# Decay, K, V and R projected in four column tiles, with new engine orders

### What is the reference?

```python
xxx = jnp.tanh((xn + sx * maa_x) @ maa_w1).reshape(b, l, 5, 1, 32)
xxx = jnp.matmul(xxx, maa_w2).reshape(b, l, 5, E)
x5 = xn[:, :, None] + sx[:, :, None] * (maa_stack + xxx)
w = jnp.exp(-jnp.exp(time_decay + jnp.tanh(x5[:, :, 1] @ decay_w1) @ decay_w2))
r = (x5[:, :, 3] @ Wr.T).reshape(b, l, H, S)
k = (x5[:, :, 0] @ Wk.T).reshape(b, l, H, S)
v = (x5[:, :, 2] @ Wv.T).reshape(b, l, H, S)
g = jax.nn.silu(x5[:, :, 4] @ Wg.T)

def step(s, rkvw):
    r_t, k_t, v_t, w_t = rkvw
    a = k_t[:, :, :, None] * v_t[:, :, None, :]
    out = jnp.einsum('bhk,bhkd->bhd', r_t, u * a + s)
    return (a + w_t[:, :, :, None] * s, out)
...
x = x + att * g @ Wo.T
```

### What does the change do?

Decay, K, V and R are computed with 32 columns of the weight held fixed and the 128 tokens of one sequence moving. The four sequences go to the four column tiles of TensorE (`tile_position=(0, 32 b)`), each of which writes 32 partitions of PA; eight such steps k fill the eight rows. The result lies in the recurrence's layout. `turn` on VectorE is gone; ScalarE copies K, V and R out of PA in halves, and takes the first exponential of the decay from PA in halves. Tokens keep the order (sequence, time) in the mixed inputs. The order strings of all four engines are replaced by other strings, found by a search six times as long.

```diff
@@ -103,31 +103,31 @@
 ORDER = {
...
 }
@@ -299,10 +299,6 @@
         m_h = [X5[i][:].rearrange("p h b t -> p (h b t)").rearrange("p (m n) -> p m n", m=4)[:, k] for i in range(2) for k in range(4)]
         halves_xt = XT[:].rearrange("p h n -> p (h n)")[:, 0:512].rearrange("p (h n) -> p h n", h=HALF)
 
-        def blocks(buf):
-
-            return buf.rearrange("p h b t -> p h (b t)").rearrange("p h (a b t) -> p h a b t", a=TB, b=NB)
-
         def bias_rows(k):
             return bias3[:, k]
 
@@ -457,24 +453,8 @@
                     elif use > 3:
                         dve.wait_ge(sem["r_proj"], u.at("r_proj", 2 * (use - 3)))
 
-                    split = lambda ap: ap.rearrange("p b (a t) -> p a b t", a=TB)
-                    for h in range(HALF):
-                        v.tensor_tensor(blocks(X5[use % 2][:])[:, h], split(pa4(h)), split(XN[:, h, :, 1:T + 1]), ALU.add)\
-                            .then_inc(sem["r_mixed"], 1)
-
-                def turn(u, n, dst):
-
-                    to = dst.rearrange("p k (a t) -> p a k t", a=TB)
-                    of = PA[:].rearrange("p (a k h) -> p a k h", a=TB, h=32)
-                    for k in range(2):
-                        if n == 0:
-                            dve.wait_ge(sem["r_decay"], u.at("r_decay", k + 1))
-                        else:
-                            dve.wait_ge(sem["r_proj"], u.at("r_proj", 2 * (n - 1) + k + 1))
-                        if k:
-                            yield
-                        two = slice(TB // 2 * k, TB // 2 * (k + 1))
-                        v.transpose(to[:, two], of[:, two]).then_inc(sem["r_turned"], 1)
+                    for h in range(HALF):
+                        v.tensor_tensor(X5[use % 2][:, h], pa4(h), XN[:, h, :, 1:T + 1], ALU.add).then_inc(sem["r_mixed"], 1)
 
                 def centre_values(u):
 
@@ -550,27 +530,11 @@
                     yield
                     yield from mix_low_rank(u, 0)
                     yield
-                    if u.index >= 2:
-                        dve.wait_ge(sem["r_yg"], u.at("r_yg", -2))
-                    yield from turn(u, 0, Gt[u.index % 2][:].rearrange("p h b t -> p (h b) t"))
-                    yield
                     yield from mix_low_rank(u, 1)
                     yield
-                    if u.prior:
-                        dve.wait_ge(sem["r_out"], u.at("r_out", 0))
-                    yield from turn(u, 1, K_[:])
-                    yield
                     yield from mix_low_rank(u, 2)
                     yield
-                    if u.prior:
-                        dve.wait_ge(sem["r_y"], u.at("r_y", 0))
-                    yield from turn(u, 2, V_[:])
-                    yield
                     yield from mix_low_rank(u, 3)
-                    yield
-                    if u.prior:
-                        dve.wait_ge(sem["r_rs"], u.at("r_rs", 0))
-                    yield from turn(u, 3, R_[:])
                     yield
                     yield from mix_low_rank(u, 4)
                     yield
@@ -632,7 +596,7 @@
                         dve.wait_ge(sem["r_yn"], u.at("r_yn", h + 1))
                         v.tensor_tensor(YG[:, h].rearrange("p b (a t) -> p a b t", a=TB),
                                         GN[:, h].rearrange("p (a b t) -> p a b t", a=TB, b=NB),
-                                        blocks(Gt[u.index % 2][:])[:, h], ALU.mult).then_inc(sem["r_yg"], 1)
+                                        Gt[u.index % 2][:, h].rearrange("p b (a t) -> p a b t", a=TB), ALU.mult).then_inc(sem["r_yg"], 1)
                     for k in range(2):
                         yield
                         dve.wait_ge(sem["r_o"], u.at("r_o", k + 1))
@@ -877,6 +841,10 @@
                         s.activation(w["CR"][:, 512 * k:512 * k + 512], w["r_out"][:, 512 * k:512 * k + 512], ACT.Tanh, scale=0.5)\
                             .then_inc(sem[n + "_rr"], 1)
 
+                def rows_of(k):
+
+                    return PA[:, 512 * k:512 * k + 512].rearrange("p (j t) -> p j t", j=RS // 2)
+
                 def first_column(u, c):
 
                     if c >= 2:
@@ -900,14 +868,25 @@
                     s.activation(thT[0:DEC, :], PA[0:DEC, 0:512], ACT.Tanh).then_inc(sem["r_dec"], 1)
 
                     yield
+                    if u.index >= 2:
+                        act.wait_ge(sem["r_yg"], u.at("r_yg", -2))
+                    E_ = Gt[u.index % 2][:].rearrange("p h b t -> p (h b) t")
+                    for k in range(2):
+                        act.wait_ge(sem["r_decay"], u.at("r_decay", k + 1))
+                        s.activation(E_[:, RS // 2 * k:RS // 2 * (k + 1)], rows_of(k), ACT.Exp).then_inc(sem["r_turned"], 1)
                     act.wait_ge(sem["r_turned"], u.at("r_turned", 2))
-                    E_ = Gt[u.index % 2][:].rearrange("p h b t -> p (h b) t")
-                    link(s.activation(E_, E_, ACT.Exp))
                     yield
                     if u.prior:
                         act.wait_ge(sem["r_rs"], u.at("r_rs", 0))
                     s.activation(W_[:, :, 1:T], E_[:, :, 0:T - 1], ACT.Exp, scale=-1.0).then_inc(sem["r_w"], 1)
                     act.wait_ge(sem["r_w"], u.at("r_w", 1))
+                    for n, dst, free in ((1, K_, "r_out"), (2, V_, "r_y"), (3, R_, "r_rs")):
+                        for k in range(2):
+                            yield
+                            if k == 0 and u.prior:
+                                act.wait_ge(sem[free], u.at(free, 0))
+                            act.wait_ge(sem["r_proj"], u.at("r_proj", 2 * (n - 1) + k + 1))
+                            s.activation(dst[:, RS // 2 * k:RS // 2 * (k + 1)], rows_of(k), ACT.Copy).then_inc(sem["r_turned"], 1)
                     yield
                     for h in range(HALF):
                         act.wait_ge(sem["r_wg"], u.at("r_wg", h + 1))
@@ -1259,11 +1238,11 @@
                     fill(3)
                     yield
                     pe.wait_ge(sem["r_dec"], u.at("r_dec", 1))
-                    for a in range(TB):
-                        last = t.matmul(PA[:, a * C:(a + 1) * C],
-                                        thT[0:DEC + 1, a * P:(a + 1) * P],
-                                        r_(L, "dw2")[0:DEC + 1, :], start=True, stop=True)
-                        if a % 2:
+                    for k in range(RS):
+                        for b in range(NB):
+                            last = t.matmul(PA[RH * b:RH * b + RH, k * T:(k + 1) * T], r_(L, "dw2")[0:DEC + 1, RH * k:RH * k + RH],
+                                            thT[0:DEC + 1, b * T:(b + 1) * T], start=True, stop=True, tile_position=(0, RH * b))
+                        if k % 4 == 3:
                             last.then_inc(sem["r_decay"], 1)
                     for f, w in ((1, "Wk"), (2, "Wv"), (3, "Wr")):
                         yield
@@ -1274,16 +1253,17 @@
                         wt = rh_(L, w)
                         if u.fresh and f == 2:
                             pe.wait_ge(sem["wv_centred"], L + 1)
-                        for k in range(2):
-                            if k:
+                        for k in range(RS):
+                            if k == RS // 2:
                                 yield
                             for h in range(HALF):
                                 if k == 0:
                                     mixed(f + 1)(h)
-                                for a in (2 * k, 2 * k + 1):
-                                    last = t.matmul(PA[:, a * C:(a + 1) * C], src[:, h, a * P:(a + 1) * P], wt[:, h],
-                                                    start=(h == 0 and a == 2 * k), stop=(h == HALF - 1), skip_group_check=True)
-                            last.then_inc(sem["r_proj"], 1)
+                                for b in range(NB):
+                                    last = t.matmul(PA[RH * b:RH * b + RH, k * T:(k + 1) * T], wt[:, h, RH * k:RH * k + RH],
+                                                    src[:, h, b * T:(b + 1) * T], start=(h == 0), stop=(h == HALF - 1), tile_position=(0, RH * b))
+                            if k % 4 == 3:
+                                last.then_inc(sem["r_proj"], 1)
                     yield
                     yield from maa_last(4, turned(3))
                     yield
```

More of the change, by code:

```diff
@@ L105 @@
     "VectorE":
[L106 to L110, removed]
@@ L111 @@
-        "RARRAARRAARHHRRAAAHARHHAARRRAHRAHRAARHHRRHHRHHRHHAHHRRRAHHARHHARARARARHARARARAHAARARRARARAARRRAAAHHA"
-        "HRAARRRARRARRARARRARRAAHHHAAAAAAAAAAAAHHAHAAAAAAAAAHHHAAAAH",
+        "HHHHHHHHHHAHHHHRRHRRRRRRRHRRRRHRHHRHHRRRHHRHRRRRHHRAAAHHARHHAAARAAARRRRAARRAARRAARARARAHRHARRAAAHHRA"
+        "AAHRHAHARRRRAHHHRARAAAAHHAAHHAAAHHARRAARRRRARAARAARARAARAAARRAHARHRAAARRHHRHARRAHRHHARRAHHRAAAAHHAAA"
+        "HHAAAHHRRAARRRHHARHAARHARHAARHHAARAARARRAARHHHAARRAHHRAAHHARRRRARAHHRARARARAARRRRAAAHHRARRHAHARRRAAR"
@@ L113 @@
```

(23 more changed lines are left out.)

### What does the profiler show before the change?

The page is one execution under the profiler, slowest core; times in us unless marked ns, Lnnn a source line. Parts: engine busy times, 40 slices in busy tenths (PEclk is TensorE's granted clock), DMA queues, the critical chain, the costliest instruction groups (busy, mean ns, idle before and its releaser), DMA issues.

```text
span 1202.2 us, 15093 instructions
## 1 busy us (share of the span) xinstructions
PE 1072.1 (89%) x5730; PEld 777.2 (65%) x5730; DVE 830.1 (69%) x1142; ACT 518.0 (43%) x1593; POOL 114.4 (10%) x100
## 2 busy tenths in 40 slices
PE   6756989989998998986999798999989999899988
PEld 5534557756775666663777476675767657776767
DVE  5697589867987689778966797638975688613220
ACT  1002225732555145611475266423663155635672
POOL 1002010101010011002100202002010011000000
PEclk9978898999798989987999989898999979999999
DMA  9100010000000000000000100001000000000000
GB/s 376 58 0 1 1 29 5 1 1 27 7 1 1 18 14 3 1 1 18 14 3 1 29 5 1 2 9 28 6 1 1 26 15 3 1 9 10 22 10 17
DMA packets 14474, 23.35 MB, mean 19 GB/s; under 512 B 3905, under 2 KB 11201, under 8 KB 13762
## 3 DMA queue, kind: packets, MB, share of 16 engines
q1 hardware_dynamic: 14402, 22.39, 5.5%
HBM read 17.13 MB, written 2.10 MB: 16 GB/s over the span
## 4 chain that ended last, share of the span: by engine, by line
PE 61%; DVE 23%; ACT 7%; issue 4%; POOL 4%; DMA 1%; SPq 0%; DVEq 0%; ACTq 0%; POOLq 0%
PE PB L1317 7%; PE PA L1284 6%; PE QB L1397 5%; PE PB L1147 5%; DVE S_ L598 5%; PE QA L1413 4%; ACT big L1021 4%; PE QA L1147 4%; DVE A L492 3%; PE QB L1106 3%; PE QB L1400 2%; PE PA L1137 2%; PE QA L1137 2%; PE QA L1424 2%; PE PA L1202 2%
## 5 line engine op out<-in xcount | busy, mean ns | idle before, releaser
L1021 ACT ACTIVATE big<-QB,nmax 128x128 f32<-128x128 f32 x512 | 181.7, 376 | 92.9 <-DVE nmax L694 92.3
L1317 PE MATMUL PB<-A,common_w 128*128 128x256 f32 x512 | 134.1, 405 | 22.0 <-DVE A L606 21.9
L598 DVE TENSOR_TENSOR_SCAN S_<-W_,A 128x1024 f32<-128x1024 f32 x64 | 151.8, 2387 | 0.2
L694 DVE TENSOR_REDUCE nmax<-QB 128x4 f32<-128x512 f32 x128 | 86.7, 684 | 58.1 <-PE QB L1397 47.6
L1317 PEld LDWEIGHTS PB<-A,common_w 128*128 128x128 f32 x512 | 99.2, 204 | 41.5 <-DVE A L606 24.8
L1021 ACT ACTIVATION_READ_ACCUMULATOR big<-QB,nmax 128x1 f32 x512 | 109.9, 215 | 0.0
L1284 PE MATMUL PA<-rwkv_w,X 128*128 128x256 f32 x384 | 92.5, 393 | 13.2 <-DVE X L462 13.2
L1397 PE MATMUL QB<-big,QX 128*128 128x256 f32 x384 | 104.3, 396 | 0.0
L1413 PE MATMUL QA<-common_w,big 128*128 128x128 f32 x512 | 86.7, 296 | 7.7 <-ACT XT L1030 6.6
L1284 PEld LDWEIGHTS PA<-rwkv_w,X 128*128 128x128 f32 x384 | 73.7, 196 | 27.9 <-DVE X L462 16.0
L1413 PEld LDWEIGHTS QA<-common_w,big 128*128 128x128 f32 x512 | 65.7, 151 | 34.3 <-issue 17.0
(11 more groups left out here) (192 smaller groups left out, 1867.7 us busy)
## 6 DMA issues: line engine op xcount, KB each, us to landing
rwkv_w<-in_rwkv_w SPq DMA_DIRECT2D x2, 2866.0 KB, 14.5
QX<-big SPq DMA_DIRECT2D x96, 32.0 KB, 1.9
attn_w<-in_attn_w SPq DMA_DIRECT2D x2, 1031.5 KB, 16.7
mlp_w<-in_mlp_w SPq DMA_DIRECT2D x1, 2052.0 KB, 23.4
X<-in_x SPq DMA_DIRECT2D x4, 512.0 KB, 16.6
ctx<-in_ctx SPq DMA_DIRECT2D x4, 512.0 KB, 3.4
ctx<-in_ctx_t SPq DMA_DIRECT2D x4, 512.0 KB, 3.5
out<-XT SPq DMA_DIRECT2D x4, 256.0 KB, 2.0
```

The lines of the kernel that those rows point to most:

```text
L598: last = v.tensor_tensor_scan(S_[:, d].rearrange("p k t -> p (k t)"), W_[:].rearrange("p k t -> p (k t)"), A_[c % 2][:, d].rearrange("p k ...
L694: v.tensor_reduce(nmax[:, n % 2], bank(2 + n % 2).rearrange("p (j s) -> p j s", j=JH), AX.X, ALU.max, negate=True).then_inc(sem["a_max"], 1)
L1021: last = s.activation(PR[:, n % 2, j], bank(2 + n % 2)[:, j * T:(j + 1) * T], ACT.Exp, bias=nmax[:, n % 2, j:j + 1], accum_out=den[:, b, h ...
L1317: last = t.matmul(y, ident, A_[c % 2][:, :, k], start=(c % 2 == 0 and k == 0), stop=False, skip_group_check=True)
```

### What were the times without the change?

| | before |
|---|---|
| median of 3 runs (lowest to highest) | 1204.37 us (1202.99 to 1204.55) |
| profiled execution, and its span | 1204.0 us, 1202.2 us |
| PE (TensorE matmul) busy | 1072.1 us, 89% of the span, 5730 instructions |
| PEld (TensorE weight load, overlaps PE) | 777.2 us, 65%, 5730 |
| DVE (VectorE) busy | 830.1 us, 69%, 1142 |
| ACT (ScalarE) busy | 518.0 us, 43%, 1593 |
| POOL (GpSimd) busy | 114.4 us, 10%, 100 |
| mean granted TensorE clock | 0.929 of full speed |
| chain that ended last, by engine | PE 61%, DVE 23%, ACT 7%, issue 4%, POOL 4%, DMA 1% |

### What happened to the run time?

The kernel now needs 2.3% less time.

The kernel became faster: 1175.99 us (median of 4 runs, 1174.74 to 1177.51) against 1203.68 us of before in the same session, a ratio of 0.977 with a 95% interval of 0.9753 to 0.9787. That is 27.7 us less. The profiled execution spans 1173.0 us, that of before 1202.2 us.

The account below looks back on a forecast made before the run. TensorE, busy 89% of the span, was taken to bound the kernel. 1204 + 6 (tiles) - 22 (VectorE's queue) - 3 (exponential) = 1185 us, stated as 1188 for evictions held on ScalarE; 8 times in 10 between 1165 and 1210.

Parts of the forecast that it names:

- TensorE pays about 10 us for the column tiles, some 6 us of it in the time: Projections on TensorE: 448 32-column instructions per unit replace 56 full-width ones, +1.2 us a unit, +10 us, some +6 on the chain.
- Half of VectorE's 45 us comes back as time, 22 us: VectorE's queue: it loses 64 transposes of 705 ns, 45 us; its other work moves up, half counted as gain, 22 us.
- Where a turn stood exposed, 0.6 us of ScalarE replaces 0.7 us of VectorE, which gives little: Between a projection and the next low-rank product: 0.6 us of ScalarE replaces 0.7 us on the chain, little gain.
- The direct exponential saves one latency per unit, some 3 us: Decay's exponential, taken directly: one latency saved per unit, some 3 us in all.
- The new order counts as nothing either way: Order strings of the engines: the new order was counted as neither gain nor loss.
- The way to the slower side that was named: Tiles take 0.0316 us or more, +16 to +25 us of TensorE, while evictions queue on ScalarE: 1212 us; slower 0.20.

### Why was the prediction right in direction and too small in size?

Forecast were 1188 us, between 1165 and 1210; measured were 1175.99 us, 27.7 us less than before instead of 16. The direction was in part luck: the forecast counted the new order (the fixed sequence in which each engine issues its steps) as nothing, and with the old order the same change made the kernel 10 us slower.

The main cause of the gain is that the evictions of decay, K, V and R (the taking of a result out of PSUM) moved from VectorE to ScalarE, together with an order searched for that. With the evictions put back on VectorE as plain copies, in the same new order, the kernel took 1212.67 us; with ScalarE evicting it takes 1175.99 us: 36.7 us. Neither part gained by itself. The new order with the old projections and VectorE's turns (the block transposes that the change removes) took 1204.67 us, the same as before. The new projections with ScalarE evicting took 1213.95 us in the old order. The column tiles cost 8.0 us (from 1204.67 us with the old projections to 1212.67 us with the tiles, both with VectorE evicting and in the new order). One rival is untested: the longer search was made only for the kernel with ScalarE evicting. No run gave such a search to the kernel before, or to the kernel with copies on VectorE, so it is open how much of the 36.7 us another order would have won back there.

- **TensorE pays about 10 us for the column tiles, some 6 us of it in the time.** Right: 8.0 us. TensorE's work, counted at the upper clock level (busy time less half of what ran at the lower one), rose by as much: from 1009.1 to 1017.3 us in the new order (with VectorE evicting), and from 1002.1 to 1009.7 us in the old one (with the evictions moved as well). The four tiles do run side by side; 120 of these products took 3.48 us, 0.029 us each, between the two prices (0.0275 and 0.0316 us) that the attention's products in the same tiles had shown before the change.
- **Half of VectorE's 45 us comes back as time, 22 us.** As forecast, by VectorE's freed queue alone, this did not come: in the old order VectorE had 43 us less to do and the kernel was slower. In the new order the term was too small: the move was worth 36.7 us. There, 64 reductions of that size on VectorE, whose results nobody reads, cost 9.3 us, and letting each of them also wait for its half of the projection, as the turns did, cost 11.2 us more. An instruction on VectorE delayed the work behind it by its wait as well as by its duration, and the waits (40.7 us in all) are as long as the work (43.0 us). The last 16.1 of the 36.7 us go to the late release of TensorE and what else differs with it (next point).
- **Where a turn stood exposed, 0.6 us of ScalarE replaces 0.7 us of VectorE, which gives little.** Between the kernels before and after this came out: TensorE waited 8.6 us for the turns and waits 7.4 us for ScalarE. The step failed in that it compared durations, which leaves out what the new order makes of the choice: a copy on VectorE came behind whatever stood ahead of it in that queue, and in the new order TensorE waited 22.2 us for the old turns and 20.9 us for copies on VectorE. The last 16.1 us hold this late release; ScalarE's relief from the copies and the place of the decay's exponential changed in the same step, and no run separates them.
- **The direct exponential saves one latency per unit, some 3 us.** No row and no run shows this term by itself; its effect lies within the 36.7 us.
- **The new order counts as nothing either way.** True with the old projections, false with the new ones. The new projections and copies on ScalarE took 1213.95 us in the old order, in which only the letters of the turns were replaced, and 1175.99 us in the new one: 38 us. With the old projections the two orders differ by 0.9 us. The order and the move are worth something only with one another, and the sum treated them as separate terms.
- **The granted clock was not in the sum.** TensorE ran at 2.4 GHz or at half of that, and by the profiled executions the clock carries most of what TensorE gained: before, 140.0 us of its work ran at the lower level, after 57.4 us, and half of the difference is 41 us. Its idle time fell by only 4.8 us, and the work that remains, counted at the upper level, rose by 17 us, of which the tiles explain about half and the new order most of the rest (with the old projections it raises it from 1002.1 to 1009.1 us). Of the move from VectorE to ScalarE, 18.0 us is less idle time of TensorE (143.3 to 125.3 us) and 42.3 us is less work at the lower level (99.7 to 57.4 us), which is 21 us of time. The unused reductions that wait for nothing cost their time in this way too: in the profiled execution TensorE's idle time stayed (125.3 and 123.3 us) and its work at the lower level rose to 94.7 us. These splits are of one execution each. That the lower level is a cost and not only a sign of idle time was shown apart: without 114 filler products of TensorE the kernel after took 12.7 us longer, as the products behind them ran at half speed (3.75 instead of 1.97 us for the same eight).

The way to the slower side that was named, evictions that queue on ScalarE while the tiles cost more, did not come about in the new order, where TensorE waits for ScalarE's evictions for 7.4 us. A slower result did come in the old order, 1213.95 us, but not by ScalarE: TensorE waits there for ScalarE's copies and exponentials for 7.2 us. It keeps the old order's 148.3 us at the lower clock and pays for the tiles. Why the old order could not use VectorE's free time is not settled. Part is seen in the traces: TensorE waited for VectorE's turns for only 8.6 us before, against 20.9 us with copies on VectorE in the new order, so the old order had little to win there; and the attention's first score products, 32 rows each, still ran partly at the lower clock (510 ns on average, 418 ns in after). No run searched an order for the new projections from the old one, nor changed TensorE's order alone.

The page "TensorEngine Tiling (Array Packing)" of the Trainium skill says under PSUM Bottleneck that tiling speeds up TensorE but not the copying out of PSUM, and that ScalarE and VectorE should both be used for that. No run here shares these evictions between the two; with VectorE doing them all the kernel took 1212.67 us, with ScalarE 1175.99 us, in an order searched for ScalarE. The tiles gave TensorE no speed here: they cost 8.0 us, in place of products of the full 128 x 128.

### What carries over to other kernels?

Price an eviction by the moment at which its engine can take it, not by its duration: on a loaded in-order engine a copy costs its own time, the standing still until its input is there, and the wait of whoever needs the result, here some 9, 11 and up to 16 us. A layout change that removes no product may pay all the same if it lets an engine that is free do the eviction; here the fixed order had to be made anew with it, since neither part gained alone. And read busy time of TensorE together with its granted clock: here 41 us, by estimate, came back in products that the change had mostly not touched.

### What did the hardware show that was not expected?

- 64 reductions of 0.68 us on VectorE, whose results nobody reads, left TensorE's idle time as it was (125.3 and 123.3 us) and yet raised its work at the lower clock from 57.4 to 94.7 us, in the one execution profiled of each.
- Taking 114 filler products (17 us) out of the first unit cost 12.7 us, as the products behind them ran at half speed (3.75 instead of 1.97 us for the same eight).
- The clock fell not only after idle time: in the kernel before, TensorE was busy for 18.29 us of the 18.44 us ahead of a stretch of 13.66 us at the lower level, and for 13.13 us of that stretch (start:end us, length us, PE busy us and instructions, granted clock, DMA share, GB/s):

```profile
160.00:178.44 18.44, 18.29 (x76) 1.00 0.17 47
```
